# A graph attention and gated expert kernel: first edge loop on pairs of tiles, scores from a linear part and |s|, and scatters of 128 rows

## The chip, the cores and the metric

The kernel runs on one core of a Trainium2 chip. The metric is the device time of one execution in microseconds (us). Engines are named as in the profile: PE (TensorE), PEld (its weight loads), DVE (VectorE), ACT (ScalarE), POOL (GpSimd), SP (SyncE, which only issues DMAs).

## The reference

```
# x: 12500 x 256; 200000 edges (src, dst), dst sorted and dense for small nodes; edge_attr: 200000 x 16
xn   = layernorm(x)
x_l, x_r = xn @ W_l.T + b_l, xn @ W_r.T + b_r            # 4 heads of 64
s    = leaky_relu(x_l[src] + x_r[dst] + edge_attr @ W_e.T, 0.2)   # with one self loop per node
alpha= softmax over the edges of a node of einsum(s, att)
h    = sum over the edges of a node of alpha * x_l[src]  + bias
x    = x + xn + silu(h)
# a second graph, 131072 edges, 4 heads of 4 values, gives top-2 gates of four experts
x    = x + sum_e gate_e * (gelu(z @ W1_e + b1_e) @ W2_e + b2_e),  z = layernorm(x)
```

The softmax needs, for each node, the maximum over its edges, the sum of exponents and the weighted sum of the rows x_l[src].

## The kernel before

Nodes are cut in 98 blocks of 128. Edges are sorted by block on the chip, cut in tiles of 128 edges that all point into one block, and the tiles are handled in groups of four. The stages, in order of time:

- **Sorting** (`vector_buckets`, `pool_scatter1`). The edges of the first graph lie as 125 partitions by 1600 columns. DVE counts each block's edges (L376, 98 turns over all columns), and then ranks the edges: for each pair of blocks, over five parts of 320 columns, six dependent instructions (L419, L423, L426, L429). After each part POOL may scatter its columns: one indirect DMA per column (L523) stores 125 records of 19 words into the DRAM table `records`, 1600 in all. They go in chunks of 32 columns; ahead of each chunk POOL copies slot, source, row and attributes into a staging tile (L509 to L515) and starts the load of the attributes of a later chunk (L499).
- **Nodes** (`vector_nodes` and its partners), 49 pairs of blocks: layernorm, the two products with 512 columns, and stores of `xl_table`, `xr_table`, `xh_table`. After it DVE counts and ranks the second graph's edges (98 turns of 512 columns). The first edge loop starts when POOL's scatters have landed.
- **First edge loop**, 415 groups. Each engine runs its own list of instructions, a step of which handles several groups at once; semaphores order them, and nothing is reordered. A loop body holds eight groups. For a group t: SP loads the records and per tile the block's 128 target rows (`trow`, L749); POOL gathers the 128 source rows of each tile (`tab`, L762), and, between, scatters the second graph's records (L570, four per group for 256 groups). PE transposes the one-hot tiles (L782, L784), sums target row, attributes and source row per edge into PSUM (L800, L803, L805), ACT and DVE make the leaky relu (L899, L963), DVE multiplies by the attention (L981) and sums per head (L991). The score is split in a high and a low bf16 part (L994, L999); PE spreads it against a penalty of -1e30 (L816, and eight products of L821 per tile), DVE takes each tile's maximum per node (L1014), updates the running maxima (L1044 to L1046, L1049), PE carries them back to edges (L832), DVE subtracts (L955), ACT takes the exponent (L904) and scales the source rows (L912), PE sums them per node (L841, L845) and DVE adds them to the accumulator in SBUF with a rescale (L1030 four times and L1032, per tile).
- **Finish** (49 pairs of blocks: self loops, bias, silu, layernorm), the **second edge loop** (281 groups, the same scheme with rows of 20 values), gates, and the **experts**.

PE's body for group t does: masked scores of t (tiles 0 and 1), transposes of t+2, masked scores (2 and 3), aggregates of t-1 and sums of t+2 in turn, `edge_max` of t. So a group passes through two to three bodies.

Of the kernel before, what the change touches and what calls it, by code (L numbers as in the profile page):

```python
# [16 lines left out]
F32 = mybir.dt.float32  # L17
# [16 lines left out]
GROUP = 4  # L34
SLOTS = 4
# [5 lines left out]
class Graph:  # L41
# [4 lines left out]
    def __init__(self, name, edges, rows, chunk, dims, width, words, extra):  # L46
        self.name, self.edges, self.rows, self.cols, self.chunk = name, edges, rows, edges // rows, chunk
# [6 lines left out]
        assert self.rows * self.cols == edges and self.cols % (2 * chunk) == 0  # L54
# [3 lines left out]
G1 = Graph("gnn", 200000, 125, 32, DIMS, HEADS * (DIMS + 1), 2 + EDGE_DIM + 1, EDGE_DIM + 1)  # L58

G2 = Graph("ffn", 131072, 128, 32, EXPERTS, HEADS * (EXPERTS + 1) + HEADS, 2, 0)  # L60
# [88 lines left out]
def build(nc, x, src1, dst1, attr, w_lr, b_lr, w_e, att, bias, w_gat, att_src, att_dst, b_gat,  # L149
          ln_gamma, ln_beta, w1, b1, w2, b2, src2, dst2, out):  # L150
    ctx = ExitStack()
    with ctx:
# [46 lines left out]
        att_sb = sb("att_sb", [P, FEAT])  # L199
        bias_sb = sb("bias_sb", [P, FEAT])  # L200
# [23 lines left out]
        passed = hits_so_far  # L224
        tile_iota_store = part(G1.tiles)
# [33 lines left out]

        tab = wide_part(SLOTS, GROUP * G1.width)  # L260
        trow = wide_part(2, GROUP * FEAT)
# [4 lines left out]
        relu = staged_attr[:, :, :].rearrange("p o n -> p (o n)")[:, 0:GROUP * FEAT]  # L266
        score = sb("score", [P, SLOTS, GROUP * HEADS])
        score_hi = sb("score_hi", [P, 2, GROUP * HEADS], BF16)
# [15 lines left out]
        nxl = wide_part(2, 2, HEADS * (DIMS + 1))  # L284
# [18 lines left out]
        s_weights = sem("weights_loaded")  # L303
        s_dve = sem("vector_step_done")
# [13 lines left out]
        attr_used = sem("attr_used")  # L318
# [32 lines left out]
        RANK_PARTS = 5  # L351
# [4 lines left out]
        def sync_edges(sp, g, src, dst):  # L356
            b, r = bucket[g], g.rows
            sp.dma_start(b["dst"][0:r, :], dst.rearrange("(p c) -> p c", p=r)).then_inc(edges_loaded[g], 16)
            sp.dma_start(b["src"][0:r, :], src.rearrange("(p c) -> p c", p=r)).then_inc(edges_loaded[g], 16)

        def vector_buckets(v, g, n, first):
            b, r, c = bucket[g], g.rows, g.cols
            v.wait_ge(edges_loaded[g], 32)
# [1321 lines left out]
```

## Time and profile before

| | |
|---|---|
| median of 3 runs | 14061.94 us (14037.9 to 14070.38) |
| span of the profiled execution | 14070.0 us |
| PE busy | 10112.2 us, 72% |
| DVE busy | 9617.2 us, 68% |
| POOL busy | 6083.2 us, 43% |
| ACT busy | 3811.0 us, 27% |

The span is that of the profiled execution from its first to its last instruction. "Busy" is averaged over stages that have different limits, so the stages are read apart. In a timeline row the numbers are the start, the time that the instructions took, and in brackets the engine's idle time before them and what ended it. DVE and ACT instructions overlap by some 0.1 us, so the price of one is read from start to start.

### The profile page before, as it was taken

To read this page: it belongs to the slowest core of one execution; us is meant where nothing else is said; L and a number is where in the kernel's file an instruction comes from. 1 tells how busy PE (TensorE), PEld (TensorE's weight loads), DVE (VectorE), ACT (ScalarE), POOL (GpSimd) and SP (SyncE) were. 2 spreads that over 40 slices of the span, in tenths; PEclk is the share of its full clock that TensorE was granted. 3 is DMA by queue.
4 is the path that set the end of the run, shared out by engine and by line. 5 is a ranking of instruction groups with operands and counts; after the bars stand their busy time and mean duration, and the time that the engine had idled before them with its cause. 6 is when DMAs were issued, how large, how long until landed. Compare 5 with 4: busy or idle time off the path is not lost. (4 is left out here: it accounts for less than half of the span.)

```text
span 14070.0 us, 247316 instructions
## 1 busy us (share of the span) xinstructions
PE 10112.2 (72%) x63175; PEld 8381.2 (60%) x63175; DVE 9617.2 (68%) x33527; ACT 3811.0 (27%) x12095; POOL 6083.2 (43%) x5921
## 2 busy tenths in 40 slices
PE   0000860009999999999999996339999999979999
PEld 0000220008888888888888885227777777768777
DVE  7887238808988888888888897866666666641111
ACT  0000110005545555554545553111111111112222
POOL 0577778875666666665333331003333333310000
PEclk8555665559999999999999997556666666679999
DMA  1011331113333333333333332230000000110000
GB/s 62 8 12 16 89 74 11 10 19 83 85 84 83 85 82 85 82 85 82 85 82 84 83 84 65 72 57 7 7 6 6 7 6 6 7 23 16 16 17 15
DMA packets 861797, 664.43 MB, mean 47 GB/s; under 512 B 445223, under 2 KB 798912, under 8 KB 860613
## 3 DMA queue, kind: packets, MB, share of 16 engines
q0 software_dynamic: 208320, 278.76, 10.5%
q1 hardware_dynamic: 599492, 328.27, 8.5%
q10 hardware_dynamic: 53312, 51.59, 1.1%
q14 instruction: 636, 5.20, 0.1%
q8 instruction: 37, 0.61, 0.0%
HBM read 556.92 MB, written 99.34 MB: 47 GB/s over the span
## 5 line engine op out<-in xcount | busy, mean ns | idle before, releaser
L762 POOL DMA_INDIRECT wide<-xl_table,rec x1660 | 1674.2, 1009 | 2496.2 <-PE bank L845 1960.6
L1014 DVE TENSOR_REDUCE tmax<-bank 128x4 f32<-128x512 f32 x2784 | 1887.5, 691 | 786.9 <-PE bank L821 685.7
L523 POOL DMA_INDIRECT records<-staged_rec,staged_slot x1600 | 1989.6, 1243 | 488.8 <-issue 486.6
L762 POOL DMA_INDIRECT wide<-gate_table,rec x1124 | 1160.8, 1033 | 1841.6 <-PE bank L841 1485.5
L821 PE MATMUL bank<-ident_b,score_lo 128*128 128x128 bf16 x11136 | 1939.0, 253 | 0.0
L821 PE MATMUL bank<-ident_b,score_hi 128*128 128x128 bf16 x11136 | 1935.3, 252 | 0.0
L800 PE MATMUL bank<-wide 128*128 128x256 f32 (+1 forms) x5568 | 1468.2, 355 | 344.3 <-DMA wide<-xl_table,rec 282.7
L912 ACT ACTIVATE wide<-wide,weight 128x65 f32<-128x65 f32 x6640 | 1685.2, 341 | 13.4
L841 PE MATMUL bank<-wide 128*128 128x260 f32 (+1 forms) x5568 | 1529.9, 369 | 175.5 <-DVE wide L1009 82.7
L1030 DVE SCALAR_TENSOR_TENSOR arena<-arena,rescale,bank 128x65 f32 x6640 | 1431.6, 278 | 231.0 <-issue 198.1
L821 PEld LDWEIGHTS bank<-ident_b,score_lo 128*128 128x128 bf16 x11136 | 1296.6, 116 | 473.1 <-issue 253.7
L782 PE MATMUL bank<-ident,wide 128*128 128x128 f32 x2784 | 529.8, 324 | 1130.0 <-DVE wide L950 988.9
L816 PE MATMUL bank<-pen,ident_b 128*128 128x512 bf16 x2784 | 1269.2, 456 | 28.2 <-DVE tmax L1014 27.3
L821 PEld LDWEIGHTS bank<-ident_b,score_hi 128*128 128x128 bf16 x11136 | 1274.6, 114 | 6.1
L800 PEld LDWEIGHTS bank<-wide 128*128 128x128 f32 x5568 | 934.8, 208 | 448.5 <-issue 255.4
L570 POOL DMA_INDIRECT records<-staged_rec,staged_slot x1024 | 1019.7, 996 | 334.4 <-issue 306.4
L841 PEld LDWEIGHTS bank<-wide 128*128 128x128 f32 x5568 | 921.2, 208 | 315.7 <-DVE wide L1009 152.7
L782 PEld LDWEIGHTS bank<-ident,wide 128*128 128x128 f32 x2784 | 377.9, 172 | 1137.7 <-DVE wide L950 989.4
L803 PE MATMUL bank<-we_sb,attrT 76*128 76x256 f32 x3320 | 1000.2, 382 | 0.0
L805 PE MATMUL bank<-wide,ident 128*128 128x256 f32 x3320 | 996.9, 381 | 0.0
L832 PEld LDWEIGHTS bank<-new_max,wide 128*128 128x128 f32 x5568 | 921.7, 242 | 25.4 <-DVE fall L1049 2.6
L889 ACT COPY wide<-bank 128x512 f32<-128x512 f32 x696 | 398.6, 573 | 1903.4 <-PE bank L784 1101.0
(224 smaller groups left out, 17679.0 us busy)
## 6 DMA issues: line engine op xcount, KB each, us to landing
wide<-xr_table SPq DMA_DIRECT2D x1660, 128.0 KB
records<-staged_rec,staged_slot POOLq DMA_INDIRECT x2624
wide<-xl_table,rec POOLq DMA_INDIRECT x1660
wide<-adst_table SPq DMA_DIRECT2D x1124, 2.0 KB
wide<-gate_table,rec POOLq DMA_INDIRECT x1124
records<-wide SPq DMA_DIRECT2D x4, 3942.5 KB, 25.9
rec<-records SPq DMA_DIRECT2D x415, 38.0 KB
xl_table<-wide ACTq DMA_DIRECT2D x49, 260.0 KB, 2.8
```

The lines of the kernel that those rows point to most:

```text
L523: nc.gpsimd.indirect_dma_start(out=out_rows, out_offset=bass.IndirectOffsetOnAxis(ap=staged_slot[0:r, o, j:j + 1], axis=0), in_=staged_rec ...
L570: nc.gpsimd.indirect_dma_start(out=out_rows, out_offset=bass.IndirectOffsetOnAxis(ap=staged_slot[:, 0, j:j + 1], axis=0), in_=staged_rec2[ ...
L762: nc.gpsimd.indirect_dma_start(out=tab[:, o, j * g.width:(j + 1) * g.width], out_offset=None, in_=gathered[g], in_offset=bass.IndirectOffs ...
L800: last = nc.tensor.matmul(dst, ohT[:, o, j, :], trow[:, t.half, j * width:(j + 1) * width], start=True, stop=not is1)
L803: nc.tensor.matmul(dst, attrT[:, o, :], we_sb[:, j, :], start=False, stop=False)
L805: last = nc.tensor.matmul(dst, ident[:, :], row, start=False, stop=True)
L816: nc.tensor.matmul(bank[:, :].rearrange("p (h e) -> p h e", h=HEADS), ident_b[:, :], pj.unsqueeze(1).broadcast_to([P, HEADS, P]), start=Tr ...
L821: last = nc.tensor.matmul(bank[:, h * P:(h + 1) * P], half[:, t.half, c:c + 1].broadcast_to([P, P]), ident_b[:, :], start=False, stop=(h = ...
L841: last = nc.tensor.matmul(AGG[j % 2][:, 0:g.sums], oh[:, o, j, :], tab[:, o, j * g.width:j * g.width + g.sums], start=True, stop=True)
L912: last = nc.scalar.activation(row, row, ACT.Copy, scale=weight[:, j * HEADS + h:j * HEADS + h + 1])
L1014: nc.vector.tensor_reduce(tmax[:, j, :], MASKED[j % 2][:, :].rearrange("p (h e) -> p h e", h=HEADS), AX.X, ALU.max).then_inc(s.m_read, 1)
L1030: nc.vector.scalar_tensor_tensor(a[:, c], a[:, c], r, bank[:, c], ALU.mult, ALU.add)
```

## The change

- First graph: edges lie as 128 partitions by 1563 columns (the last has 64 edges), so a scatter stores 128 records and there are 1563. Each block's tiles are padded to an even number, so that tiles 2p and 2p+1 of a group are of one block: 1756 tiles in 439 groups, where there were 1660 in 415. Attributes are loaded by SP straight into the staging tile, in pieces of 64 bytes. Counts are made on a bf16 copy of the block numbers. Ranks are made in parts of 64, 256, 320, 320, 320 and 283 columns.
- The counts of the second graph come before the node stage, and its ranks are made inside it, two half blocks of work per pair of nodes.
- Scores: leaky_relu(s) is 0.6 s + 0.4 |s|. The linear part is folded into four more columns of the node table (`wl_linear`) and a small product of the attributes (`we_linear`); the edge loop needs only |s|. The source rows are no more added by PE, but by DVE while it copies the sums out of PSUM (`add_rows`).
- The score's two bf16 parts are transposed once per group (`score_transpose`, `turn`), and the spread per tile and head is one product with a column of a constant `select`, where it was two.
- Per pair of tiles: one load of target rows, one aggregate in PSUM (two products of 277 columns that accumulate, L845's 17 columns being now part of the row), one maximum, and one rescale and one addition on DVE over all four heads.
- The second edge loop's code keeps its instructions.

```diff
--- before.py
+++ after.py
...
-G1 = Graph("gnn", 200000, 125, 32, DIMS, HEADS * (DIMS + 1), 2 + EDGE_DIM + 1, EDGE_DIM + 1)
+G1 = Graph("gnn", 200000, 32, DIMS, HEADS + HEADS * (DIMS + 1), 2 + EDGE_DIM + 1, EDGE_DIM + 1, 2)
...
-        tiles = (edges + BLOCKS * (P - 1)) // P
+        tiles = (edges + BLOCKS * (run * P - 1)) // (run * P) * run
...
-        RANK_PARTS = 5
+        RANK_WIDTHS = (64, 256, 320, 320, 320, G1.cols - 1280)
+        RANK_LINKS = 6
...
+                n.link(nc.vector.tensor_scalar(hit_b[:, 0:c], block_b[:, 0:c], iota[:, bass.ds(h, 1)],
...
+        def vector_ranks1(v, n):
+            at = 0
+            for width in RANK_WIDTHS:
                 n0 = n.value
                 with v.Fori(0, BLOCKS // 2) as hh:
+                    n.value = n0 + hh * RANK_LINKS
+                    rank_blocks(v, G1, n, hh, at, width)
...
+                for j in range(width):
+                    last = isinstance(k, int) and (k * 2 + o) * ch + j == g.full
+                    r = g.rest if last else P
                     nc.gpsimd.indirect_dma_start(
                         out=out_rows, out_offset=bass.IndirectOffsetOnAxis(ap=staged_slot[0:r, o, j:j + 1], axis=0),
                         in_=staged_rec[0:r, o, j * w:(j + 1) * w], in_offset=None).then_inc(scattered[o], 16)
...
+        def sync_attributes(sp):
+            def load(k, o, width):
+                wait(sp, scattered[o], k * (16 * ch))
+                rf = staged_rec[:, o, 0:ch * w].bitcast(F32).rearrange("p (c w) -> p c w", w=w)[:, :, 2:2 + EDGE_DIM]
...
+                sp.dma_start(rf[:, 0:whole, :], a[:, bass.ds((k * 2 + o) * ch, whole), :]).then_inc(attr_loaded[o], 16)
...
+                rank_blocks(v, G2, n, q, 0, half)
                 wait(v, h_ready, q + 1)
                 wait(v, node_stored[o], k * 48)
                 nc.vector.tensor_tensor(flat(nxh[:, o, :, :]), flat(nx[:, o, :, :]), flat(nh[:, o, :, :]),
                                         ALU.add).then_inc(xh_ready, 1)
+                rank_blocks(v, G2, n, q, half, half)
...
+                for p in range(PAIR):
+                    sp.dma_start(trow[:, t.half, p * FEAT:(p + 1) * FEAT],
+                                 xr_table[bass.ds(regs[2 * p] * P, P), :]).then_inc(s.trow[t.half], 16)
...
+                for j in (2 * p, 2 * p + 1):
+                    dst = SUM[p][:, (j % 2) * FEAT:(j % 2 + 1) * FEAT]
+                    nc.tensor.matmul(dst, ohT[:, o, j, :], trow[:, t.half, p * FEAT:(p + 1) * FEAT],
+                                     start=True, stop=False)
+                    last = nc.tensor.matmul(dst, attrT[:, o, :], we_sb[:, j, :], start=False, stop=True)
...
+            def masked(t, j):
+
+                for h in range(HEADS):
+                    c = j * HEADS + h
+                    last = nc.tensor.matmul(MASKED[j % 2][:, h * P:(h + 1) * P],
+                                            select[:, c:c + 1].broadcast_to([2 * GROUP * HEADS, P]), scoreT[:, t.half, :], start=False, stop=(h == HEADS - 1))
+                last.then_inc(s.m_psum, 1)
...
+                    pe.wait_ge(s.pay, t.g * GROUP + (j + 1))
+                    last = nc.tensor.matmul(AGG[p][:, 0:g.acc], oh[:, o, j, :],
+                                            tab[:, o, j * g.row + HEADS:(j + 1) * g.row],
+                                            start=(j % 2 == 0), stop=(j % 2 == 1))
+                last.then_inc(s.agg_psum, 1)
...
+            def body(t, left):
+                start = isinstance(t.g, int) and t.g == 0
+                penalty(t, 0)
+                penalty(t, 1)
+                wait(pe, s.scoreT, t.g + 1)
+                masked(t, 0)
+                masked(t, 1)
+                if left >= 2:
+                    transposes(t.near(2))
+                for j in (2, 3):
+                    penalty(t, j)
+                    masked(t, j)
+                if left >= 1:
+                    linear(t.near(1))
+                if not start:
+                    aggregate(t.near(-1), 0)
+                if left >= 2:
+                    sums(t.near(2), 0)
+                if not start:
+                    aggregate(t.near(-1), 1)
+                edge_max(t)
+                if left >= 1:
+                    score_transpose(t.near(1))
+                if left >= 2:
+                    sums(t.near(2), 1)
...
+            def body(t, left):
+                start = isinstance(t.g, int) and t.g == 0
+                if not start:
+                    exponent(t.near(-1))
+                    weigh_rows(t.near(-1), (0, 1))
+                if left >= 1:
+                    size(t.near(1), 0)
+                if left >= 2:
+                    copies(t.near(2))
+                if not start:
+                    weigh_rows(t.near(-1), (2, 3))
+                if left >= 1:
+                    size(t.near(1), 1)
+                rescales(t)
...
+            def total(t):
+
+                sc = score[:, t.slot, :]
+                wait(v, s.linear, t.g + 1)
+                n.wait()
+                n.add(nc.vector.tensor_tensor(tile_base[:, :].rearrange("p (j h) -> p j h", h=HEADS),
+                                              LINEAR.rearrange("p (j h) -> p j h", h=HEADS),
+                                              tab_rows(t.slot)[:, :, 0:HEADS], ALU.add))
+                n.link(nc.vector.tensor_reduce(sc, sums_sb[:, :].rearrange("p (c d) -> p c d", d=DIMS), AX.X, ALU.add))
+                n.link(nc.vector.tensor_tensor(sc, sc, tile_base[:, :], ALU.add))
+                n.link(nc.vector.tensor_copy(score_split[:, t.half, 0:GROUP * HEADS], sc))
+                nc.vector.tensor_tensor(score_split[:, t.half, GROUP * HEADS:], sc, score_split[:, t.half, 0:GROUP * HEADS],
...
+                u, b = t.near(1), t.near(-1)
+                if not start:
+                    shift(b)
+                if left >= 1:
+                    add_rows(u, 0)
+                tile_max(t, range(GROUP))
+                if left >= 1:
+                    add_rows(u, 1)
+                wait(v, s.m_read, t.g * GROUP + GROUP)
+                tm = tmax[:, :, :].rearrange("p (q j) h -> p q j h", j=2)
+                n.add(nc.vector.tensor_tensor(pair_max[:, :, :], tm[:, :, 0, :], tm[:, :, 1, :], ALU.max))
+                if not start:
+                    scale_old(b, before_regs, 0)
+                wait(v, s.me_psum, t.g - (SLOTS - 1))
+                wait(v, s.rescale, t.g - (SLOTS - 1))
+                n.wait()
+                maximum(t, regs, 0)
+                if left >= 1:
+                    weigh(u, 0)
+                n.wait()
+                maximum(t, regs, 1)
+                if not start:
+                    add_new(b, before_regs, 0)
+                n.wait()
+                falls(t)
+                if not start:
+                    scale_old(b, before_regs, 1)
+                if left >= 1:
+                    weigh(u, 1)
+                    total(u)
+                if not start:
+                    n.wait()
+                    add_new(b, before_regs, 1)
+                if left >= 3:
+                    onehots(t.near(3))
+                if left >= 1:
+                    turn(u)
```

In the first edge loop's body, PE before, from the end of a body to the next one's start (L800, L803 and L805 are the last sums, L832 is `edge_max`, L816 the penalty, L821 the spread of the high and the low part):

```order
L800 MATMUL bank<-wide 128x256
L803 MATMUL bank<-we_sb,attrT 128x256
L805 MATMUL bank<-wide,ident 128x256
L832 MATMUL bank<-new_max,wide 128x4 x4
L816 MATMUL bank<-pen,ident_b 128x512
L821 MATMUL bank<-ident_b,score_hi 128x128
L821 MATMUL bank<-ident_b,score_lo 128x128
```

The same place after (L921 is `edge_max`, L897 the transpose of the next group's scores, L882 and L884 the second half of the sums of t+2, L903 the penalty, L910 the spread, L869 the one-hot transposes):

```order
L921 MATMUL bank<-new_max,wide 128x4 x4
L897 MATMUL bank<-ident_b,score_split 32x128
L882 MATMUL bank<-wide 128x256
L884 MATMUL bank<-we_sb,attrT 128x256
L882 MATMUL bank<-wide 128x256
L884 MATMUL bank<-we_sb,attrT 128x256
L903 MATMUL bank<-pen,ident_b 128x512 x2
L910 MATMUL bank<-scoreT,select 128x128 x8
L869 MATMUL bank<-ident,wide 128x128 x4
```

Half of the sums now stands behind a product that needs the next group's finished scores, and ahead of that group's first spread.

DVE after, at the end of a body and the start of the next (L1077 ends the scores, L1106 adds a pair's aggregate, L1040 makes one-hots, L1083 copies the transposed scores, L1045 subtracts the maxima, L1057 adds the source rows, L1088 is a tile's maximum; the others set registers and waits):

```order
L1077 TENSOR_TENSOR score_split<-score,score_split 128x16 [waits vector_step_done]
L115 REGISTER_ALU [waits vector_step_done]
L1106 TENSOR_TENSOR arena<-arena,bank 128x277 [waits aggregate_in_psum_gnn]
L1040 TENSOR_TENSOR wide<-iota,rec 128x512 [waits aggregate_in_psum_gnn,records_4_gnn]
L1083 COPY scoreT<-bank 32x128 [waits scoreT_in_psum_gnn]
L818 ISA
L818 TENSOR_LOAD gate_rows
L1045 TENSOR_TENSOR shifted<-score,bank 128x16 [waits edge_max_in_psum_gnn]
L115 ISA
L1057 TENSOR_TENSOR staged_attr<-bank,wide 128x512 [waits gathered_3_gnn,sum_in_psum_gnn]
L115 ISA
L1088 TENSOR_REDUCE tmax<-bank 128x4 [waits masked_in_psum_gnn]
```

Between the end of the scores and the first maximum that needs them DVE has five instructions on data; before, the split parts (L999) were followed by one tile's accumulation (L1030, L1032), L950 and L955.

## Rows read from the trace of the kernel before

**Rows 1.** Stages: us, busy of PE, PEld, DVE, ACT, POOL, then PEclk, DMA, GB/s

```profile
core 0 of [0], span 14070.0 us
478.00:3113.00 2635.00, 538.50 (x795) 175.67 (x795) 1524.38 (x3028) 98.57 (x295) 2093.71 (x1844) 0.53 0.17 31
3113.00:8680.00 5567.00, 5103.60 (x36887) 4472.95 (x36888) 4922.33 (x18625) 2770.04 (x9524) 2710.23 (x2780) 0.98 0.31 83
9462.00:12440.00 2978.00, 2717.17 (x17976) 2307.44 (x17976) 1935.69 (x9265) 426.14 (x1124) 1160.82 (x1124) 0.65 0.09 7
```

**Rows 2.** The scatters by line: ns min/median/max, first and last start

```profile
L523 POOL DMA_INDIRECT records<-staged_rec,staged_slot x1600: 1172/1187/2041, 478.7 to 3110.9; - x178
...
L570 POOL DMA_INDIRECT records<-staged_rec,staged_slot x1024: 963/982/2064, 3242.9 to 6623.3; - x171
```

**Rows 3.** Timeline of POOL at the end of the sorting

```profile
3106.42 1.19 POOL L523 DMA_INDIRECT records<-staged_rec,staged_slot  x1 [0.30 <-issue]
```

**Rows 4.** L523's busy time in two stretches (count), PEclk, DMA, GB/s

```profile
480.00:1340.00 860.00, 645.94 (x533) 0.50 0.11 11
...
2210.00:2785.00 575.00, 438.88 (x318) 0.50 0.10 10
```

**Rows 5.** Timeline of DVE: one turn of the ranking, 320 columns, to the next

```profile
902.62 0.86 DVE L419 TENSOR_SCALAR arena<-arena,iota 125x320 f32<-125x320 f32 x2 [0.43 <-DVE arena L429]
...
907.06 0.89 DVE L419 TENSOR_SCALAR arena<-arena,iota 125x320 f32<-125x320 f32 x2 [0.43 <-DVE arena L429]
```

**Rows 6.** L433, which ends each of the seven parts: first and last start

```profile
L433 DVE TENSOR_SCALAR arena<-arena x7: 326/328/429, 473.9 to 2786.8; 125x320 int32<-125x320 f32 x5, 128x512 int32<-128x512 f32 x2
```

**Rows 7.** Groups by form, 0 to 3100 us: busy, mean ns, idle before

```profile
L376 DVE TENSOR_SCALAR_CACHE_REDUCE arena<-arena,iota 125x1600 f32<-125x1600 f32 x98 | 184.2, 1879 | 44.6 <-DVE arena L376 44.3 <-DVE arena L371 0.3
L376 DVE TENSOR_SCALAR_CACHE_REDUCE arena<-arena,iota 128x1024 f32<-128x1024 f32 x98 | 125.3, 1279 | 44.6 <-DVE arena L376 44.3 <-DVE arena L371 0.3
```

**Rows 8.** Timeline of DVE in the node stage, one pair of blocks

```profile
1421.23 0.17 DVE L667 RECIPROCAL rstd<-root 128x2 f32<-128x2 f32 x1 [11.02 <-ACT root L619]
```

**Rows 9.** DMA issues: a store in 12544 pieces of 96 bytes, last number us to landing

```profile
gate_table<-gate_rows SPq DMA_DIRECT2D x1, 1176.0 KB, 13.2
```

**Rows 10.** Timeline of PE in the first edge loop, one group

```profile
7810.02 0.38 PE L816 MATMUL bank<-pen,ident_b 128*128 128x512 bf16 x1
...
7810.68 0.38 PE L816 MATMUL bank<-pen,ident_b 128*128 128x512 bf16 x1
...
7811.35 0.61 PE L782 MATMUL bank<-ident,wide 128*128 128x128 f32 x4
...
7815.91 0.60 PE L803 MATMUL bank<-we_sb,attrT 76*128 76x256 f32 x2
7816.35 0.59 PE L805 MATMUL bank<-wide,ident 128*128 128x256 f32 x2
...
7822.00 0.95 PE L832 MATMUL bank<-new_max,wide 128*128 128x4 f32 x8
```

**Rows 11.** Timeline of DVE, the same group, and the loop's turn

```profile
7810.88 1.35 DVE L1014 TENSOR_REDUCE tmax<-bank 128x4 f32<-128x512 f32 x2 [0.41 <-PE bank L821]
7812.15 0.68 DVE L963 SCALAR_TENSOR_TENSOR staged_attr<-bank,staged_attr 128x512 f32<-128x512 f32 x1
...
7815.06 0.91 DVE L1030 SCALAR_TENSOR_TENSOR arena<-arena,rescale,bank 128x65 f32 x4
...
7819.95 1.22 DVE L991 TENSOR_REDUCE score<-staged_attr 128x16 f32<-128x1024 f32 x1
7821.20 0.17 DVE L994 CAST score_hi<-score 128x16 bf16<-128x16 f32 x1
...
7826.85 0.17 DVE L955 TENSOR_TENSOR shifted<-score,bank 128x16 f32<-128x16 f32 x1 [3.68 <-issue]
```

**Rows 12.** Timeline of PE: first loop behind that turn, then second loop

```profile
7827.17 1.07 PE L782 MATMUL bank<-ident,wide 128*128 128x128 f32 x4 [2.88 <-DVE shifted L955]
...
11003.95 1.81 PE L832 MATMUL bank<-new_max,wide 128*128 128x4 f32 x8
```

More of the change, by code:

```diff
@@ L442, in tensor_buckets @@
+                v.sem_inc(slots_ready[G1], -(-width // (2 * G1.chunk)))
+                at += width
+            assert at == G1.cols
         def tensor_buckets(pe, g, k):
-            r = g.rows
             pe.wait_ge(s_bucket_in, 3 * k + 1)
-            nc.tensor.matmul(banks[0][:, 0:BLOCKS], ones[0:r, :], counts[0:r, :], start=True, stop=True)
-            nc.tensor.matmul(banks[1][:, 0:BLOCKS], before[0:r, :], counts[0:r, :],
+            nc.tensor.matmul(banks[0][:, 0:BLOCKS], ones[:, :], counts[:, :], start=True, stop=True)
@@ L447, in tensor_buckets @@
+            nc.tensor.matmul(banks[1][:, 0:BLOCKS], before[:, :], counts[:, :],
                              start=True, stop=True).then_inc(s_bucket_mm, 1)
@@ new lines, in pool_gnn_loop, with gather @@
+        def pool_gnn_loop(pool):
+            g, s = G1, sig[G1]
+            def gather(t):
+                o = t.slot
+                pool.wait_ge(s.rec[t.rec], t.rec_uses * 16 + 16)
+                wait(pool, s.agg_psum, (t.g - (SLOTS - 1)) * PAIR)
+                settle(pool, s_settled)
+                for j in range(GROUP):
+                    nc.gpsimd.indirect_dma_start(
+                        out=tab[:, o, j * g.row:j * g.row + g.width], out_offset=None, in_=xl_table,
+                        in_offset=bass.IndirectOffsetOnAxis(ap=rec[:, t.rec, j * g.words:j * g.words + 1], axis=0)
+                    ).then_inc(s.tab[o], 16)
+            run_all(pool, g.groups, gather, lambda k, o: pool_scatter2(pool, k, o), SCATTER2_RUNS)
@@ L974, in lrelu @@
-                last.then_inc(s.s_used, 1)
+                wait(v, s.s_psum, t.g * 2 + (q + 1))
+                if q == 0:
+                    wait(v, s.tab[t.slot], t.uses * 64 + 64)
+                rows = tab[:, t.slot, 0:GROUP * g.width].rearrange("p (j w) -> p j w", w=g.width)
+                nc.vector.tensor_tensor(
+                    score[:, t.slot, q * 8:(q + 1) * 8].rearrange("p (j h) -> p j h", h=HEADS),
+                    SUM[q][:, :].rearrange("p (j f) -> p j f", f=FEAT)[:, :, 0:HEADS],
+                    rows[:, 2 * q:2 * q + 2, g.sums:g.sums + HEADS], ALU.add).then_inc(s.s_used, 1)
@@ L1072, in maxima_and_scores @@
                 maximum(t, regs, 3)
-                if more and is1:
-                    weigh(u)
                 add(2)
@@ L1094, in body @@
                     before_regs, regs = list(r8)[:GROUP], list(r8)[GROUP:]
-                if is1 and not start:
-                    shift(t.near(-1))
                 tile_max(t, (0, 1))
-                if not is1 and not start:
+                if not start:
                     shift(t.near(-1))
```

678 lines of the change are left out of this document (422 added, 256 removed).

## The prediction, made before the changed kernel had run

> **What bounds the kernel now.** I read the busy times by stage first, then each changed stage's timeline, then the groups of instructions by form for the prices.
>
> The sorting ends with POOL. Between 478 and 3113 us its scatters fill 2094 of 2635 us [rows 1], and at the end of the stage, where nothing else runs, the next scatter starts 1.19 + 0.30 us after the last, with "issue" as the only reason for the 0.30 [rows 3]. With what a chunk of 32 adds (slot, source, row and attribute copies) a column takes 860/533 = 1.61 us beside the ranking of 320 columns, and 575/318 = 1.81 beside the second graph's ranking [rows 4]. The first scatter waits for DVE's first part, which ends at 473.9 [rows 6].
>
> In the first edge loop the stage gives 5567/415 = 13.4 us per group, DVE busy for 4922/415 = 11.9 and PE for 5104/415 = 12.3 at a clock of 0.98 [rows 1]. Taking out the fill and drain at both ends, some 38 us, a group is 13.26: 12.8 in a body plus 3.68/8 = 0.46 for the loop's turn, in which DVE waits for nothing but issue [rows 11]. DVE is the engine in front: its idle time in a body is some 0.8 us, 0.41 of it for the first masked tile [rows 11]. So its own chain is 12.8 - 0.8 = 12.0 us.
>
> The second loop is another case: PE is busy 2717 of 2978 us with a clock of 0.65 [rows 1], and the same eight small products take 1.81 us there and 0.95 in the first loop [rows 10, 12].
>
> **The change, part by part: sorting.** A turn of the ranking takes 907.06 - 902.62 = 4.44 us at 320 columns [rows 5], and the second graph's 98 turns of 512 columns take 5.89 each (2210 to 2787 [rows 4, 6]): 2.03 us and 0.0075 per column. The new first part of 64 columns is 49 x 2.5 = 123 us where 49 x 4.3 to 4.44 = 210 stood, so the first scatter comes at about 478 - 87 = 393 if counting costs the same. POOL ends its 64 columns near 480 and waits for the second part: 256 columns, 49 x 3.95 = 194, ready at 587. From there 320 columns are ranked in 218 us and scattered in over 400, so POOL never waits again.
>
> What a scatter of 128 rows costs is not in the trace for these records. The nearest row goes the same way (SBUF to the same kind of table), of 128 rows but shorter ones: median 982 ns, against 1187 for 125 rows [rows 2]. The price lies between 0.98 (the count of rows decides) and 1.19 (the length of the record decides); I take 0.98, since shorter records alone can hardly give 0.2 us where the transfer engines are only some tenth busy [rows 4]. The Trainium skill ("DMA: Bandwidth & Descriptors", section "Why a DMA increments its semaphore by 16 and not by 1") says that a DMA is spread over the largest number of engines, at most 16, that divides the slowest dimension of both sides: 16 for 128 rows, 5 for 125. By it the step of this sum stands, by the price of 1.19 it falls to the third rival's; the two rows differ in rows and record length at once, so the trace cannot say which is the cause.
>
> POOL's attribute copy goes too. Per column a chunk adds 1.61 - 1.49 = 0.12; I take 0.05 of it off (bounds 0 and 0.12). So 1.61 becomes 1.35 and 1.81 becomes 1.55. DVE's list after the first graph's ranks (end near 1443) is: counts of the second graph, 98 x (1.28 + 0.45) = 170 [rows 7], to 1640 with the small work between; then 49 node pairs with two half ranks each, 2 x 5.89 plus 3.6 of own work = 15.4, so 755 us, to 2395. The ranks fall into the 11.0 us in which DVE waits for ACT in a pair [rows 8], which costs nodes nothing much; the whole is over before POOL. POOL: 780 columns from 587 to 1640 at 1.35, 490 to 2400 at 1.55, the last 229 at 1.31: end at **2700 where it was 3112, -410 us**. Bounds: at 1.19 the columns cost 0.21 more, 1499 x 0.21 = +315, so -95. If counting in bf16 halves the 98 turns of 1.88 [rows 7], -90 more, -500; I take nothing, as no row shows this form in bf16. The attributes' loads are now 4096 short pieces issued by SP: the nearest row stores 12544 pieces in 13.2 us [rows 9], and a chunk is used every 32 x 1.35 = 43 us. Hidden; without cover each chunk would add up to 13.2, +600 in all, which I exclude.
>
> **First edge loop.** It has 439 groups, 24 more. DVE's chain per group, from 12.0:
> - 16 accumulations (0.91 per four) and four of 17 columns: 4 x 0.91 = 3.6 gone [rows 11]; two scalings and two additions of 277 columns come, 0.36 each (half of a 512-column operation of 0.68 [rows 11]): 1.4. Net **-2.2**.
> - 12 running-maximum operations become 7: 5 x 0.07 overlapped = **-0.35**.
> - Two more small dependent steps in the score, at 0.21 each (the 0.17 of L994 [rows 11] and the start of the next): **+0.42**. Adding the source rows is one pass of 512 columns, as the relu's was (0.68): 0. Copying the turned scores: **+0.2**.
>
> That is 10.05. Then a new wait. After its scores are finished DVE has some 1.9 us of work until the first maximum: one addition 0.36, one-hots 0.5, turn 0.17, shift 0.17, add_rows 0.68. PE has, from the same moment, the transpose of scores 0.1, half the sums (4 x 0.435 = 1.74 [rows 10]), two penalties and the first spread. A tile's penalty with eight spreads is 0.66 [rows 10], so the penalty is 0.22 and four spreads 0.22: 0.66 for these three, and some 0.3 of semaphores: 2.8. DVE waits **0.95** for the first tile and 0.15 for the third. With the loop's turn, 0.46: **11.6** per group with the full clock.
>
> PE's work falls by 4 products of sums at 0.435, 4 x 0.22 of spreads and four small aggregates, 3.0 in all: 12.3 becomes 9.3 (9.1 at full clock). So PE, busy 92% now, would idle 2 us and more in each group, in small portions, chiefly behind `edge_max`. The trace shows what follows idling: after 2.88 us without work four transposes took 1.07 where they take 0.61 [rows 10, 12]. The segment that DVE waits on, some 2.4 us of PE work, would double at half clock: 0 to +2.4 us. I take a third, **+0.8**, since the first loop now idles once in eight groups and keeps 0.98, and the second, with much smaller work between waits, has 0.65 [rows 1]. So 12.4 per group. The Trainium skill ("TensorE: Matmul & The Clock Gate", section "A second HAM failure mode: psum-queue depth-cycling") tells of a kernel in which short idling between groups of matmuls made the clock swing, and the throughput fell though each matmul was at its usual length. It speaks against this change: with it in full force the sum is the fourth rival's, with none of it the second's.
>
> 439 x 12.4 + 38 = 5482 against 5541: **-59 us**. POOL's part, four gathers and up to four scatters of some 1.3 us, is 10.6 per group: hidden up to there. SP loads half as many target rows, off the path.
>
> **Finish, second loop, experts.** The finish gets two more linked steps of 0.21 on DVE for each of 49 pairs: **+20**. The others keep their instructions.
>
> **Sum:** 14070.0 (the profiled execution; the median of the three runs is 8 us or 0.06% below) - 410 - 59 + 20 = **13620 us**.
>
> **The rivals.** 0.2%, some 28 us, is about what a measurement of this kernel can tell from no change.
>
> 1. *As forecast*: 13450 to 13800 by the bounds of the chunk overhead and of a clock loss of 0.4 to 1.2 us per group. Chance 0.48.
> 2. *The clock stays full.* For it: PE's longest idling, 2.88 us, is met once in eight groups now, and the clock averages 0.98 [rows 1, 12]. 11.6 per group, 439 x 0.8 = 350 less: **13270**. Chance 0.17.
> 3. *The scatter's price stays at 1.19.* Then the record's 76 bytes, not the 125 rows, make it; rows 2 holds both apart only together. -95 in place of -410: **13935**. Chance 0.15.
> 4. *Slower: PE's clock falls through the loop* as in the second, where it is 0.65 with PE busy 91% [rows 1]. Then 9.1/0.65 = 14.0 plus 0.4 of waits is 14.4 per group, 6360 us in place of 5541: 14070 - 410 + 819 + 20 = **14500**. It decides from 13.4 us per group, where the loop loses what the sorting gains. Against it: the work in a group is long products, and nothing idles 3 us at a time. Chance 0.11.
> 5. *More is gained ahead of the loop*: cheap counting in bf16, or scatters below 0.98 + 0.30: 13450 to 13530. Chance 0.09.
>
> **How the numbers follow.** The predicted time is the first case's. The range, 13230 to 13950, takes in the first three and the fifth nearly whole, and leaves out the fourth and the tails. Faster: 0.87, all but the fourth and a mixed end of the third; slower: 0.10; the strip within 0.2%: 0.03.
>
> **What the changed profile would show.** First scatter at 393 (an earlier one: bf16 counting is cheap); its median at 0.98 us, 1.35 from start to start, and POOL's last near 2700, with DVE done before it. In the loop the idle time of DVE ahead of the tile maximum at about 1 to 1.5 us where 0.41 stood, and PE's granted clock between 0.85 and 0.95; at 0.98 the second rival is right, at 0.65 the fourth. A scaling or addition of 277 columns at 0.36 us, the add_rows at 0.68. The forecast is wrong above all if the 128-row scatter costs what the 125-row one does, or if a group takes 11.6 or 13.4 us rather than 12.4; in a smaller way if the nodes, with ranks between, end after POOL, when the loop would wait for `xl_table` and not for records.

## The result, and the profile after

The changed kernel takes 14097.6 us (median of 12 runs, 14065.6 to 14108.4), the kernel before 14064.2 (12 runs): a ratio of 1.0019, interval 1.001 to 1.0028, so 0.2% slower. Forecast was 13620 in a range of 13230 to 13950. The profiled execution has a span of 14096.1. By stage:

```profile
376.00:2708.00 2332.00, 610.56 (x1383) 275.00 (x1383) 1608.47 (x3435) 105.79 (x344) 1724.83 (x1707) 0.55 0.18 34
2708.00:8738.00 6030.00, 5249.01 (x26344) 3805.74 (x26345) 4452.69 (x12301) 2969.16 (x10538) 2812.45 (x2876) 0.84 0.25 62
8738.00:9480.00 742.00, 307.46 (x1075) 236.70 (x1074) 599.58 (x1478) 120.13 (x293) 33.90 (x49) 0.50 0.24 70
9480.00:12450.00 2970.00, 2691.88 (x17769) 2288.78 (x17770) 1916.30 (x9144) 422.28 (x1112) 1140.74 (x1120) 0.64 0.11 7
12450.00:14096.00 1646.00, 1470.27 (x6784) 1242.31 (x6781) 282.88 (x673) 395.98 (x848) 73.15 (x104) 0.97 0.06 18
```

The columns are those of [rows 1]. Before, the stages ended at 3112, 8695, 9462, 12440 and 14070. So the sorting ends 404 us earlier, the first edge loop takes 6030 us where it took 5583 (+447), the finish 25 less, the second loop 8 less, the experts 16 more: +26. All that the sorting gained is lost in the loop. Of its 447 us, 327 are the 24 groups that came with the pairs of tiles (24 x 13.6), the rest is a group that takes 0.3 us longer, although DVE and PE have less to do in it: PE's granted clock is 0.84 where it was 0.98.

Sorting, by the scatters' line (duration ns min/median/max, first and last start) and POOL's scatters in two stretches:

```profile
L545 POOL DMA_INDIRECT records<-staged_rec,staged_slot x1563: 919/971/1922, 376.2 to 2706.8; - x196
...
600.00:1440.00 840.00, 640.19 (x576) 0.50 0.11 12
1700.00:2380.00 680.00, 514.15 (x465) 0.63 0.32 76
```

```profile
L459 DVE SCALAR_TENSOR_TENSOR arena<-arena x8: 224/491/692, 374.2 to 2424.2; 128x320 int32<-128x320 int32 x3, 128x512 int32<-128x512 int32 x2, 128x64 int32<-128x64 int32 x1, 128x256 int32<-128x256 int32 x1
...
L400 DVE TENSOR_SCALAR_CACHE_REDUCE arena<-arena,iota 128x1563 bf16<-128x1563 bf16 x98 | 180.7, 1843 | 44.7 <-DVE arena L400 44.4 <-DVE arena L395 0.3
```

The scatter's median is 971 ns where 1187 stood [rows 2]. A column costs 840/576 = 1.46 us. DVE's ranks, now between the nodes, end at 2424, before POOL's last scatter at 2707. Counting in bf16 takes 1843 ns for 1563 columns, the same per column as in f32 [rows 7].

The first loop. PE in one group with full clock, then in one with a slow stretch, up to the next group's transpose of scores (start, time taken, idle before and releaser); last, its idle time there over the whole loop:

```profile
7039.77 0.23 PE L897 MATMUL bank<-ident_b,score_split 128*32 128x128 bf16 x1 [2.06 <-DVE score_split L1077]
7040.47 0.60 PE L884 MATMUL bank<-we_sb,attrT 76*128 76x256 f32 x2
...
7048.69 0.95 PE L921 MATMUL bank<-new_max,wide 128*128 128x4 f32 x8
7051.70 0.23 PE L897 MATMUL bank<-ident_b,score_split 128*32 128x128 bf16 x1 [2.06 <-DVE score_split L1077]
7052.43 1.06 PE L884 MATMUL bank<-we_sb,attrT 76*128 76x256 f32 x2
...
7054.99 0.98 PE L903 MATMUL bank<-pen,ident_b 128*128 128x512 bf16 x2
...
7065.31 0.23 PE L897 MATMUL bank<-ident_b,score_split 128*32 128x128 bf16 x1 [2.06 <-DVE score_split L1077]
...
L897 PE MATMUL bank<-ident_b,score_split 128*32 128x128 bf16 x439 | 105.1, 239 | 716.1 <-DVE score_split L1077 715.6
```

DVE beside the two, and over the whole stage (busy, mean ns, then idle before):

```profile
7042.73 1.29 DVE L1088 TENSOR_REDUCE tmax<-bank 128x4 f32<-128x512 f32 x2 [1.01 <-PE bank L910]
7044.23 1.34 DVE L1088 TENSOR_REDUCE tmax<-bank 128x4 f32<-128x512 f32 x2 [0.21 <-PE bank L910]
...
7056.33 1.29 DVE L1088 TENSOR_REDUCE tmax<-bank 128x4 f32<-128x512 f32 x2 [2.73 <-PE bank L910]
...
L1088 DVE TENSOR_REDUCE tmax<-bank 128x4 f32<-128x512 f32 x1756 | 1156.5, 688 | 1087.6 <-PE bank L910 1086.2 <-issue 1.3
```

In both groups PE idles 2.06 us behind `edge_max`. In the first its clock stays full. In the second the next products, from the sums to the penalties, take 1.06 us where they take 0.60: half the clock. DVE then waits 2.73 us for the first masked tile instead of 1.01, and the group takes 13.61 us (L897 to L897) where the first took 11.93: the difference, 1.7 us, is DVE's longer wait. The slow group is the common one; counted over PE's timeline from 2900 to 8600 us, some 290 of 418 groups have such slow sums, and some of the slow stretches last longer than this one. Over the loop DVE waits 1088/439 = 2.5 us per group there.

The mean period of a group, here and below, is read from the first and the last start of a line that runs once per group or pair. After (438 groups apart) and before (414):

```profile
L930 PE MATMUL bank<-wide x3512: 394/397/829, 2774.7 to 8734.4; 128*128 128x277 f32 x196
...
L991 DVE TENSOR_REDUCE score<-staged_attr x415: 1208/1214/1220, 3159.2 to 8674.0; 128x16 f32<-128x1024 f32 x139
```

(8734.4 - 2774.7)/438 = 13.61 us, against (8674.0 - 3159.2)/414 = 13.32 before.

### The profile page after: what moved, and what is told of

It is laid out like the page before. It is cut to its first block and busy times, and to the rows that moved or that the text cites. A ratio compares the mean times of both kernels' runs of the same rounds, so it can differ in the third digit from the quotient of the medians.

```text
span 14096.1 us, 211551 instructions
## 1 busy us (share of the span) xinstructions
PE 10336.8 (73%) x53364; PEld 7850.5 (56%) x53364; DVE 9142.2 (65%) x27651; ACT 4013.3 (28%) x13135; POOL 5800.9 (41%) x5877
## 5 line engine op out<-in xcount | busy, mean ns | idle before, releaser
L1088 DVE TENSOR_REDUCE tmax<-bank 128x4 f32<-128x512 f32 x1756 | 1156.5, 688 | 1087.6 <-PE bank L910 1086.2
L882 PE MATMUL bank<-wide 128*128 128x256 f32 x3512 | 1376.4, 481 | 3.3 <-issue 1.9
L884 PE MATMUL bank<-we_sb,attrT 76*128 76x256 f32 x3512 | 1347.7, 473 | 0.0
L930 PE MATMUL bank<-wide 128*128 128x277 f32 x3512 | 1099.9, 439 | 1.9 <-ACT wide L1000 1.9
L1255 PE MATMUL bank<-ident_b,score_lo 128*128 128x128 bf16 x4496 | 991.7, 297 | 0.0
L1255 PE MATMUL bank<-ident_b,score_hi 128*128 128x128 bf16 x4496 | 986.8, 296 | 0.0
L884 PEld LDWEIGHTS bank<-we_sb,attrT 76*128 76x128 f32 x3512 | 850.8, 242 | 170.1
L882 PEld LDWEIGHTS bank<-wide 128*128 128x128 f32 x3512 | 780.8, 234 | 196.3 <-issue 18.2
L1255 PEld LDWEIGHTS bank<-ident_b,score_lo 128*128 128x128 bf16 x4496 | 631.7, 140 | 264.6 <-issue 232.2
L930 PEld LDWEIGHTS bank<-wide 128*128 128x128 f32 x3512 | 684.3, 206 | 123.0 <-issue 2.5
L903 PE MATMUL bank<-pen,ident_b 128*128 128x512 bf16 x1756 | 729.8, 461 | 17.9 <-DVE tmax L1088 17.7
L910 PEld LDWEIGHTS bank<-scoreT,select 32*128 32x128 bf16 x7024 | 439.1, 100 | 509.8 <-issue 509.0
L1849 PE MATMUL bank<-arena,wide 128*128 (+1 forms) x3136 | 721.1, 382 | 0.0
```

The lines of the kernel that those rows point to most:

```text
L882: nc.tensor.matmul(dst, ohT[:, o, j, :], trow[:, t.half, p * FEAT:(p + 1) * FEAT], start=True, stop=False)
L884: last = nc.tensor.matmul(dst, attrT[:, o, :], we_sb[:, j, :], start=False, stop=True)
L930: last = nc.tensor.matmul(AGG[p][:, 0:g.acc], oh[:, o, j, :], tab[:, o, j * g.row + HEADS:(j + 1) * g.row], start=(j % 2 == 0), stop=(j % ...
L1088: nc.vector.tensor_reduce(tmax[:, j, :], MASKED[j % 2][:, :].rearrange("p (h e) -> p h e", h=HEADS), AX.X, ALU.max).then_inc(s.m_read, 1)
L1255: last = nc.tensor.matmul(bank[:, h * P:(h + 1) * P], half[:, t.half, c:c + 1].broadcast_to([P, P]), ident_b[:, :], start=False, stop=(h = ...
L1849: last = nc.tensor.matmul(banks[c][:, 0:2 * P].rearrange("p (t n) -> p t n", t=2), w1_sb[:, e, r, c * P:(c + 1) * P], z[:, :, r * P:(r + 1 ...
```

## The experiments

All kernels below are edits of the changed one; the diffs are cut to the lines that matter. "Ratio" is to the kernel before, measured on the same chip in the same job; the changed kernel's is 1.0019.

**A filler behind `edge_max`.** PE gets 24 products of 128 columns whose result is overwritten before it is read.

```diff
+        def extra(count):
+            for _ in range(count):
+                nc.tensor.matmul(MASKED[0][:, 0:P], ident_b[:, :], ident_b[:, :], start=True, stop=True)
...
                 edge_max(t)
+                extra(24)
```

> 24 bf16 products of 128 columns (some 1.4 us of PE work that nobody reads) stand behind edge_max in the first edge loop, where PE now waits for the scores; nothing else changes. Theory A (PE's idling there makes the clock fall, and the half clock lies on the sums that DVE waits for): the loop's low-clock time of 1904 us nearly goes, a group takes 11.9 to 12.2 us instead of 13.6, the whole about 13,350 to 13,500 us. Rival B (DVE waits because of the order of the work, whatever the clock): no gain, or up to 439 x 1.4 = 600 us slower, about 14,100 to 14,700.

Measured: 13553.6 us, ratio 0.9639 (0.9618 to 0.9661). The loop's clock and PE's place in question:

```profile
2800.00:8000.00 5200.00, 4831.68 (x35245) 3722.81 (x35244) 4236.11 (x11751) 2803.76 (x10079) 2750.94 (x2798) 0.98 0.26 69
...
L934 PE MATMUL bank<-wide x3512: 394/397/829, 2768.1 to 8191.9; 128*128 128x277 f32 x196
...
7007.91 1.50 PE L862 MATMUL bank<-ident_b 128*128 128x128 bf16 x24
7010.11 0.23 PE L901 MATMUL bank<-ident_b,score_split 128*32 128x128 bf16 x1 [0.70 <-DVE score_split L1082]
```

The clock is back at 0.98 and a group takes (8191.9 - 2768.1)/438 = 12.38 us: 1.23 less, for more work on PE. This is theory A; B is out. The gain stands a little below its lower end, since the 11.9 with which it was worked out is a group's body, and the loop's turn adds some 0.45 per group.

**Half of the sums ahead of `edge_max`**, so that DVE's wait holds less PE work; and the same with the 24 products.

```diff
+                if left >= 2:
+                    sums(t.near(2), 1)
                 edge_max(t)
                 if left >= 1:
                     score_transpose(t.near(1))
-                if left >= 2:
-                    sums(t.near(2), 1)
```

> The second half of the sums of t+2 goes ahead of edge_max, so that between the finished scores and the first masked tile PE has only one transpose, two penalties and four spreads (0.9 us of work). Theory A': the clock still falls as often, but DVE no longer waits for the slow stretch: 11.0 to 12.2 us per group, the whole 13,000 to 13,500. Rival B' (PE, at a clock of 0.84 and with 9 us of work, is itself the bound): no change, 14,000 to 14,200. Rival C (edge_max comes 1.7 us later, and the exponent, the aggregates and DVE's additions behind it become the new wait): 14,100 to 14,600.

> Both edits. If the clock and the order are two separate causes: about 10.9 to 11.5 us per group, the whole 12,950 to 13,200. If the order alone matters, as the run before; if the filler only adds work, up to 600 us slower than it.

Measured: 13962.6 us, ratio 0.9935 (0.9913 to 0.9956), and with the filler 13716.8, ratio 0.9754 (0.9732 to 0.9776). The loop's stretch and the aggregate's line, first without and then with filler:

```profile
2800.00:8000.00 5200.00, 4835.33 (x23324) 3514.33 (x23323) 3939.50 (x10883) 2592.91 (x9333) 2638.12 (x2676) 0.78 0.24 64
...
L930 PE MATMUL bank<-wide x3512: 393/397/828, 2771.1 to 8612.9; 128*128 128x277 f32 x196
...
L1083 DVE COPY scoreT<-bank 32x128 bf16<-32x128 bf16 x408 | 85.8, 210 | 366.2 <-PE bank L897 366.2
L1088 DVE TENSOR_REDUCE tmax<-bank 128x4 f32<-128x512 f32 x1632 | 1081.9, 686 | 334.4 <-PE bank L910 334.4
...
7088.53 0.23 PE L897 MATMUL bank<-ident_b,score_split 128*32 128x128 bf16 x1
7099.33 0.23 PE L897 MATMUL bank<-ident_b,score_split 128*32 128x128 bf16 x1
```

```profile
2800.00:8000.00 5200.00, 4855.41 (x34177) 3685.75 (x34176) 4119.72 (x11389) 2700.56 (x9763) 2656.88 (x2748) 0.95 0.25 67
...
L934 PE MATMUL bank<-wide x3512: 393/397/809, 2769.8 to 8353.5; 128*128 128x277 f32 x196
...
7005.60 0.23 PE L901 MATMUL bank<-ident_b,score_split 128*32 128x128 bf16 x1
...
7005.87 0.21 DVE L1088 COPY scoreT<-bank 32x128 bf16<-32x128 bf16 x1 [0.58 <-PE bank L901]
```

Without filler the idle time ahead of the tile maximum falls to 0.8 us per group, but the clock falls to 0.78: PE is now late with the transposed scores (0.9 us per group), and the period is 13.34. A group of this run whose clock stays full takes 7099.33 - 7088.53 = 10.8 us, 1.1 less than the 11.93 above, but fewer than one in four are such, and the fallen clock takes that gain away. So the changed kernel was not slow by its order alone, and the time is nearest to B', PE as the bound at a low clock. With filler the clock is 0.95, the period 12.75; here PE has no idle time ahead of the score's transpose, and DVE waits 0.58 us for it: 24 products are too long at this place. My expectation of 12,950 to 13,200 had taken the two gains as independent. They aren't: less waiting on DVE's side takes away the room for the filler.

**A shorter filler, and one in two places**, both with the sums ahead of `edge_max` (the second place is ahead of the third tile's penalty, where PE waits for the first tile's maximum).

```diff
+                extra(12, MASKED[0])
...
                     transposes(t.near(2))
+                    wait(pe, s.s_used, t.near(2).g * PAIR - 1)
+                    extra(8, SUM[0])
```

> The second half of the sums ahead of edge_max, and behind edge_max 12 products of 128 columns instead of 24 (some 0.7 us instead of 1.4). In the run with 24, DVE waited 0.58 us per group for the transposed scores, since PE came late by the filler; 12 remove that wait. Theory A (the filler's only use is that the clock stays up): 11.0 to 11.5 us per group if 12 still hold the clock, the whole 13,150 to 13,450; if 12 are too few, the clock falls as in the run with no filler, 13,800 to 13,970. Rival (the filler's length is what costs, clock or not): a third way between, 13,600 to 13,750.

> As the run with 12, and 8 more (0.45 us) ahead of the penalty of the third tile, where PE waits some 0.5 us for DVE's maximum of the first. Theory A: the clock stays up where 12 alone may not hold it, 11.0 to 11.4 us per group, the whole 13,100 to 13,400. Rival (PE's work is now the bound): 0.45 us more per group than the run with 12, 200 us slower than it.

Measured: 13489.3 us, ratio 0.9608 (0.9587 to 0.9629), and 13402.3, ratio 0.9557 (0.9541 to 0.9573). The loop of the one and of the other:

```profile
2800.00:8000.00 5200.00, 4832.07 (x30411) 3600.13 (x30412) 4243.86 (x11831) 2804.31 (x10147) 2714.46 (x2809) 0.94 0.26 69
```

```profile
2800.00:8000.00 5200.00, 5008.42 (x34512) 3791.11 (x34510) 4325.80 (x12074) 2862.03 (x10355) 2754.13 (x2846) 0.96 0.27 71
...
L934 PE MATMUL bank<-wide x3512: 394/397/829, 2769.0 to 8042.1; 128*128 128x277 f32 x196
```

More PE work per group, 0.45 us, and a shorter group (12.04 us, where the run with 12 alone has 12.28): the rival of the second run is out. Both clocks stay under 0.98, and the times lie just above the upper ends of theory A (13,450 and 13,400): its 11.0 to 11.5 us per group weren't reached in the mean.

**The filler where PE does not wait**, ahead of the first aggregate.

```diff
                     linear(t.near(1))
+                if left >= 2:
+                    wait(pe, s.s_used, t.near(2).g * PAIR - 1)
+                    extra(24, SUM[0])
```

> The changed kernel with the 24 products at another place: ahead of the first aggregate, where PE does not wait. Since PE works in order, its waiting behind edge_max shrinks by as much as with the filler behind edge_max. Theory A1 (only PE's total of work per group counts): as that run, 13,450 to 13,650. Theory A2 (what counts is that the stretch around edge_max, with its 4-column products and the wait behind them, is filled): the clock still falls, and PE ends later: 13,900 to 14,500.

Measured: 13735.7 us, ratio 0.9797 (0.9779 to 0.9815), between the two theories.

```profile
2800.00:8000.00 5200.00, 4795.18 (x34082) 3755.06 (x34082) 4105.38 (x11355) 2716.64 (x9739) 2648.69 (x2744) 0.95 0.25 66
...
7003.98 0.23 PE L901 MATMUL bank<-ident_b,score_split 128*32 128x128 bf16 x1 [0.75 <-DVE score_split L1084]
7015.91 0.23 PE L901 MATMUL bank<-ident_b,score_split 128*32 128x128 bf16 x1 [0.74 <-DVE score_split L1084]
```

The clock comes back here too, most of the way (0.95), so the place alone is not what holds it up. PE's wait behind `edge_max` shrinks from 2.06 to 0.75 us, as expected, and a group with full clock takes 7015.91 - 7003.98 = 11.93 us, as without filler: here too the filler is hidden. The mean group is 0.4 us longer than with the filler behind `edge_max`, since the clock is full for less of the time (0.95 against 0.98); why, no run shows.

**Rows per scatter.** Each stores fewer of its column's 128 records (the rest are left out, so the results are wrong and the time alone is read).

```diff
-                    r = g.rest if last else P
+                    r = g.rest if last else 125
```

> The changed kernel, each scatter of the first graph storing 125 of its 128 records (the other three of a column are left out). Record length and all else as changed. If the number of rows sets the price: L545's median goes from 971 ns back to about 1180 ns and the sorting ends some 300 us later, the whole about 14,400. If the old layout (records gathered by POOL's own copy) set it: 970 ns and no change.

> The changed kernel, each scatter of the first graph storing 127 of its 128 records (one of a column is left out). If a scatter is cheap because 128 has many small divisors (it can be shared evenly among the transfer engines): 1180 ns or more per scatter, as with 125 rows or worse, the whole 14,350 or more. If only the count of rows mattered: 970 ns, the whole 14,100.

> The same with 112 rows (seven times sixteen; 16 records of a column are left out). If even sharing makes the price: 970 ns or a little less, the whole 14,000 to 14,100. If anything below 128 full rows costs more: 1180 ns, 14,350.

The times are 14349.2, 17017.6 and 14032.7 us (one run each), and the scatter's line for 125, 127 and 112 rows:

```profile
L545 POOL DMA_INDIRECT records<-staged_rec,staged_slot x1563: 924/1181/2137, 375.6 to 2970.5; - x196
DMA to landing us min/median/max: 2.5/2.7/5.3
```

```profile
L545 POOL DMA_INDIRECT records<-staged_rec,staged_slot x1563: 924/2540/3562, 376.1 to 5626.6; - x196
DMA to landing us min/median/max: 2.9/5.6/8.7
```

```profile
L545 POOL DMA_INDIRECT records<-staged_rec,staged_slot x1563: 918/935/1751, 375.2 to 2664.6; - x196
```

At one record length the price is 0.94 us for 112 rows, 0.97 for 128, 1.18 for 125 and 2.54 for 127. It neither rises with the count of rows nor hangs on the record's length. The Trainium skill ("DMA: Bandwidth & Descriptors", section "Why a DMA increments its semaphore by 16 and not by 1") says that a transfer is shared by as many engines as the largest number up to 16 that divides the slowest dimension of both its sides: 16, 16, 5 and 1 for these four. The runs order them so. The traces don't show the engines themselves; they show that a transfer of 125 rows lands 2.7 us after its issue and one of 127 rows 5.6.

**The second loop.** It has had the low clock all along. First the 24 products at its body's end, then (on top of the run with 12 and 8) eight ahead of each pair of aggregates, where PE waits.

```diff
                     sums(t.near(2), 1)
+                if left >= 1:
+                    wait(pe, s.m_read, t.near(1).g * GROUP - 1)
+                    extra(24)
```

> The same 24 products, in the second edge loop only (behind the last sums of a body, ahead of the wait for the next scores). Theory A (the clock of 0.65 in the second loop comes from PE's waits for DVE; with the wait filled the clock stays up, and DVE, busy 6.9 us of 10.6 per group, sets the pace): 281 groups at 8 to 9 us, the whole 450 to 700 us faster than the changed kernel, about 13,500. Rival B (the many small products give the low clock, PE is the bound and the filler is only more work): 281 x 1.4 to 2.8 us slower, 14,500 to 14,900.

```diff
                     transposes(t.near(2))
+                    wait(pe, s.s_used, t.near(2).g * 2 - 1)
+                    extra(8, SUM[0])
...
                     sums(t.near(2), 0)
+                    wait(pe, s.s_used, t.near(2).g * 2)
+                    extra(8, SUM[1])
```

> The run with 12 and 8 products in the first loop, and in the second loop 8 products ahead of the first aggregates and 8 ahead of the second ones (0.45 us each at full clock), where PE waits for DVE; in the earlier run they stood behind the sums, where DVE already waited for PE. Theory A (place decides: filled where PE waits, the clock stays up for longer than one stretch): 8.5 to 9.5 us per group in the second loop instead of 10.5, 300 to 550 us faster than without, 12,850 to 13,150. Theory B (in that loop the small products themselves give the low clock, and PE is the bound): 250 to 500 us slower than without, 13,650 to 13,900.

Measured: 14170.0 us, ratio 1.0081 (1.0059 to 1.0104), and 13065.1, ratio **0.9298 (0.9275 to 0.9321)**, the fastest kernel of the study, 7% under both. A stretch of the second loop in the one and in the other, and the aggregate's line there:

```profile
9600.00:12500.00 2900.00, 2578.45 (x23700) 2269.40 (x23701) 1846.54 (x8887) 408.37 (x1077) 1086.26 (x1077) 0.82 0.09 6
...
11001.39 2.72 PE L862 MATMUL bank<-ident_b 128*128 128x128 bf16 x24
...
11005.43 0.69 DVE L1399 TENSOR_REDUCE tmax<-bank 128x4 f32<-128x512 f32 x1 [3.32 <-PE bank L1259]
```

```profile
8900.00:11400.00 2500.00, 2357.27 (x21308) 2084.41 (x21309) 1806.57 (x8785) 403.63 (x1065) 1057.13 (x1066) 0.79 0.11 7
...
L1282 PE MATMUL bank<-wide x2248: 238/266/403, 8854.4 to 11472.4; 128*128 128x20 f32 x188
```

At the end of the body the filler raises the clock from 0.64 to 0.82 and the time is 0.6% longer (1.0081 against 1.0019): neither theory had that. PE has no idle time at that place: the 24 products, 2.72 us at the low clock, stood ahead of the ones that DVE waited 3.32 us for, and took what the clock gave back. In the waits, 16 products give a period of (11472.4 - 8854.4)/280 = 9.35 us where it was 10.5, and the time is inside theory A's range.

## Why the prediction was wrong

**Sorting: right, with two sizes that cancel.** -404 us against -410. The scatter's median, 0.97 us, is as taken (0.98). The run with 125 rows has records of 76 bytes like the changed kernel and costs 1.18, so the rows, not the bytes, made the old price; that closes the third rival. The first scatter came at 376 (393 forecast). A column beside the ranks cost 1.46 us, not 1.35: the mean scatter is 640/576 = 1.11 us, above its median. Beside the nodes it cost 680/465 = 1.46, not 1.55. DVE's half ranks and nodes ended at 2424 (2395 forecast), hidden as said. Counting in bf16 gave nothing, as taken.

**The first loop: wrong, and by this the forecast fell.** The stage took 447 us more instead of 59 less: a difference of 506 us, where the whole was missed by 478. A group takes 13.61 us against 12.4, which is 530 us at 439 groups (the sum had also set the loop before at 5541 us, and it took 5583). Two terms were mis-sized:

- *DVE's own chain, 10.05 forecast.* In the group with full clock above it is 11.93 us less waits of 1.01 and 0.21, so 10.7. The first filler run, with the same steps on other line numbers, shows where it goes, DVE:

```profile
7004.56 0.42 DVE L1105 TENSOR_TENSOR arena<-arena,rescale 128x260 f32 x1
7005.14 0.17 DVE L1116 TENSOR_SCALAR old_max<-max 128x4 f32 x1 [0.15 <-DVE arena L1105]
...
7006.19 0.17 DVE L1116 TENSOR_SCALAR old_max<-max 128x4 f32 x1 [0.15 <-DVE staged_attr L1069]
...
7006.77 0.16 DVE L1121 TENSOR_TENSOR fall<-old_max,new_max 128x8 f32<-128x8 f32 x1
7007.06 0.43 DVE L1105 TENSOR_TENSOR arena<-arena,rescale 128x260 f32 x1
```

  The single operations cost what was said (0.35 for 277 columns, start to start). What was left out are the places where DVE waits for its own last result: 0.23 us from L1105 to L1116, the same behind L1069, 0.2 behind L1121, together the missing 0.66. The code before waits for its own results at the same places ahead of each maximum, but there an operation that isn't counted (`lrelu`, `accumulate`) stands between the counted one and the wait. In the changed code the rescale (`scale_old`) and the weighting (`weigh`) are themselves counted and stand right ahead of the wait; whether the maxima need them finished, and what another order gives, no run tested. The new wait for the first masked tile, 0.95 + 0.15 forecast, is 1.01 + 0.21. So 11.6 with full clock should have been 12.38, which is the period of the first filler run, and the second rival (the clock stays full) would have given not 13270 but some 13600; that run measured 13554.
- *The clock, +0.8 taken out of 0 to 2.4.* It is 13.61 - 12.38 = **1.23** us per group, 540 us in all. The prediction saw that PE would idle 2 us behind `edge_max` in each group, and [rows 12] shows the products at half speed after 2.88 us without work. But it took a third of the price because the loop before idles so once in eight groups, while the change makes such a wait in each. PE lost more work than the bound engine did: its products in a group at full clock fill 9.9 us (7039.77 to 7049.64 above) where they filled 12.1, while DVE's chain fell from 12.0 to 10.7. The 12.1 is the body from 7797.30 to the 7810.02 of [rows 10], less one wait of 0.64 us for gathered rows (L800, at 7802.59):

```profile
7797.30 0.38 PE L816 MATMUL bank<-pen,ident_b 128*128 128x512 bf16 x1
```

  The forecast's 9.1 had left out the new small products, the transpose and the linear part. The Trainium skill ("TensorE: Matmul & The Clock Gate", section "A second HAM failure mode: psum-queue depth-cycling") tells of short idling between groups of matmuls that costs throughput while the median matmul keeps its length. The traces agree: L930's median is 397 ns with a granted clock of 0.84, as in the first filler run with 0.98.

The mechanism is thus the forecast's own, DVE waiting for a stretch of PE that runs at half the clock, and the sizes of two terms were wrong. The fourth rival was nearer in its point of decision, 13.4 us per group, which was passed by 0.2, but not in its mechanism: it had the clock at 0.65 and PE as the bound, and PE still idles 716/439 = 1.6 us per group for DVE's scores. It had a chance of 0.11, and the range ended at 13950, 148 us short of the time. Both signs that it named for the loop came out past their bounds: the clock (0.84, where 0.85 to 0.95 stood) and DVE's idle time ahead of the tile maximum (2.5 us, where 1 to 1.5 stood).

**The rest.** The finish is 25 us shorter, not 20 longer; this wasn't pursued. Second loop: -8; experts: +16.

**What stays open.** Why the clock falls behind one wait of 2.06 us and not behind the next. And in the run with the sums first PE idles in most groups only some 0.5 us, at one place, with a clock of 0.78. The traces show that filling helps, not how much is needed.

## What to carry to other kernels

Before taking work off an engine that isn't the bound, ask what the freed time does: on PE here it became idling, and the clock took back 1.23 us per group of a gain that at full clock would have been 0.94 (13.32 to 12.38). Price the group at both clock levels, for the stretch of PE that the bound engine waits on, and count the waits of a short instruction for the one before it as a cost of their own. Useless work in a true wait can be worth several per cent; the same work ahead of what another engine waits for is worth nothing, even where the clock rises with it. And choose the rows of an indirect scatter by their divisors.

## What the runs showed of the hardware that I had not expected

A scatter of 127 rows takes 2.54 us, one of 128 rows 0.97. A bf16 count over 1563 columns takes 1843 ns, no less per column than in f32 (1879 for 1600). And the second loop, whose clock of 0.65 looked like a property of its small products, went to 0.79 and from 10.5 to 9.35 us per group with sixteen products more.
